# Opening of an eight-graph attention and GNN kernel reordered: first scores and value products among the last transposes, new instruction orders on every engine

## The chip, the cores and the metric

One core of a Trainium2 chip runs the whole program. The metric is device time in microseconds. The kernel before takes 1532.01 us (median of 3 runs, 1531.87 to 1532.17).

Five engines run side by side, each through its own list of instructions in order, and meet only at semaphores: PE (TensorE, matrix products), DVE (VectorE), ACT (ScalarE), POOL (GpSimd), SP (SyncE, which here issues nearly all DMAs).

## The reference, cut to what matters

Eight graphs with 1024 nodes and 256 features, each with a 1024 x 1024 adjacency `adj`. Four layers, each adding to x a function of h = relu(layernorm(x)):

```
weight = adj * exp((h Wq' + bq) (h Wk' + bk)');  x += (weight / rowsum) (h Wv' + bv)        # layer 0
x += (adj h) W1                                                                           # layer 1
x += relu([h, (adj h) / max(rowsum(adj), 1e-6)] W2')                                      # layer 2
alpha = adj * exp(leaky_relu(sj[None, :] + si[:, None] + ab)); T = alpha / rowsum         # layer 3
x += relu(h Wk[0] + T h Wk[1] + T T h Wk[2] + biases)
```

All products are wanted in float32 accuracy. The kernel splits each operand into a high part (`_hi`, a cast to fp32r) and a low part (`_lo`, the operand minus the high part) and adds three products: hi·hi, hi·lo, lo·hi.

## The kernel before, in words

The score product is rewritten: with M = Wq' Wk (made once, `m_product`), T = M h' + column bias, and scores = T' h'. A graph's first layer is then: normalise h (ACT `norm`, with mean and variance from DVE `stats` and 1/sqrt from POOL), transpose it on PE (`tr`, steps T0 to T7, one per block of 128 nodes), split it (ACT `ht`, DVE `ht`: step H), form T in four pieces (`t_product`, steps t0 to t3; t0 and t1 need blocks 0 to 3, t2 and t3 blocks 4 to 7), form the value product h Wv for each block (`pj`, J0 to J7), the scores (`score`, S0 to S15, 128 x 512 each), exponentiate (ACT `expo`, E), multiply by adj (DVE `product`, M), split (ACT then DVE `p_split`, P and L), and multiply with the values (`weigh`, W0 to W15). `split_adj` (A) splits the adjacency for layer 1, `right` (R) splits the value products.

Every engine's sequence is written out in strings of steps, a letter and a number each: `FIRST_*` for the opening that only graph 0 has, then, for each graph, `FIRST_LAYER_*`, `BLOCKS_*`, `WEIGHTS_*` and `LAST_*`. `LAST_*` already holds the statistics, transposes and T products of the next graph, so only graph 0 has an opening in which PE can't be busy. In `WEIGHTS_*` the letter V on PE (`weighed`, V0 to V7) multiplies the layer-3 weights; each V waits for its own split: E on ACT (exp), P on DVE (`product3`), W on ACT (high part) and W on DVE (low part, line 775). D and Y on DVE divide and read back the results.

The opening has extra work: PE's M0 and M1 (line 849) need wq_raw with the bias bq put in as an extra column by POOL (line 400); b and c (`column`) and o (`bias_sums`, line 871, which waits for the three small DVE operations of `biases`) make bias terms; POOL splits five weight matrices into high and low parts (lines 425 and 426), adds bv to the eight blocks of x (`add_bv`, line 414), and sums bk (lines 429 and 430). ACT issues the DMAs for Wk, Wq and bq, SP all others.

The names in the strings decide the order on an engine; semaphore waits inside each step decide when it may run.

Of the kernel before, what the change touches and what calls it, by code (L numbers as in the profile page):

```python
# [62 lines left out]
FIRST_LAYER_PE = ("J0 J1 S0 J2 S1 J3 S2 J4 S3 J5 W0 S4 J6 J7 W1 S5 W2 W3 S6 S7 W4 S8 S9 W5 W6 W7 S10 S11 S12 W8 W9 W10 "  # L63
                  "S13 W11 S14 S15 a0 W12 W13 a1 W14 W15 a2")
FIRST_LAYER_ACT = ("A0 A1 R0 E0 R1 R2 R3 E1 P0 R4 P1 E2 R5 E3 P2 R6 R7 P3 A2 E4 P4 E5 E6 E7 P5 P6 P7 A3 A4 E8 P8 E9 E10 "
                   "P9 P10 A5 N0 E11 B0 E12 P11 E13 A6 P12 P13 E14 A7 N1 B1 P14 N2 B2 E15 P15 N3 B3")
FIRST_LAYER_DVE = ("R0 R1 M0 R2 R3 M1 L0 A0 R4 R5 L1 M2 M3 A1 L2 L3 M4 L4 M5 R6 R7 A2 M6 M7 L5 L6 L7 A3 M8 A4 x0 s0 x1 "
                   "L8 M9 M10 s1 L9 L10 x2 M11 A5 L11 M12 M13 B0 x3 s2 M14 L12 s3 L13 L14 B1 B2 A6 M15 L15 A7 B3")
# [1107 lines left out]
```

## Time and profile before

| | |
|---|---|
| median of 3 runs | 1532.01 us |
| the profiled execution, its own time | 1531.73 us |
| its span, first to last instruction | 1529.9 us |
| PE busy | 1509.8 us (99% of the span) |
| DVE, ACT, POOL busy | 993.2, 793.5, 423.4 us (65%, 52%, 28%) |
| DMA | 88.79 MB, mean 58 GB/s |
| mean granted TensorE clock | 0.998 |

The profiled execution is 0.28 us below the median. Its span leaves out 1.8 us around the first and last instruction. PE is the only engine near its limit, so time can come only from three things: stretches in which PE stands idle, stretches in which it runs at a lower clock, and less PE work.

### The profile page before, as it was taken

Reading aid. Unit: us, or ns where it says so; the run is one execution under the profiler, and the core shown is the slowest. Engines: PE = TensorE matmul, PEld = TensorE weight load, DVE = VectorE, ACT = ScalarE, POOL = GpSimd, SP = SyncE. Lnnn points to the kernel's source line nnn. Section 1 sums busy time; section 2 is a strip of 40 time slices with the busy share of each in tenths; the row PEclk is TensorE's granted clock in tenths of the full one; section 3 lists DMA queues with packets and bytes.
Section 4 is the critical chain, followed back from the end, with each engine's and each line's share of the span. In section 5 each row is a group of like instructions: output and inputs, shape, how many; then the busy total and the mean of one; then the engine's idle time right before and its main releaser. Section 6 shows DMA issues by size and latency. Waiting matters only on the chain.

```text
span 1529.9 us, 27361 instructions
## 1 busy us (share of the span) xinstructions
PE 1509.8 (99%) x10268; PEld 1394.1 (91%) x10268; DVE 993.2 (65%) x2318; ACT 793.5 (52%) x1649; POOL 423.4 (28%) x888
## 2 busy tenths in 40 slices
PE   6999999999999999999999999999999999999999
PEld 5989999899998999989998899988999899998998
DVE  5755857567574676846767476674766648666474
ACT  4634746346464564545646365463745537455381
POOL 6132132321323223222323223132240322503211
PEclk9999999999999999999999999999999999999999
DMA  4210312103121031110312112220122202121021
GB/s 138 84 56 1 111 43 70 55 14 99 44 68 56 15 97 57 55 56 15 97 56 72 40 30 83 67 91 9 45 67 69 97 1 66 47 75 64 1 71 40
DMA packets 54978, 88.79 MB, mean 58 GB/s; under 512 B 3392, under 2 KB 21440, under 8 KB 54848
## 3 DMA queue, kind: packets, MB, share of 16 engines
q1 hardware_dynamic: 54160, 86.52, 17.2%
q8 instruction: 83, 1.36, 0.4%
q10 hardware_dynamic: 688, 0.53, 0.1%
q14 instruction: 47, 0.39, 0.1%
HBM read 78.65 MB, written 8.39 MB: 57 GB/s over the span
## 4 chain that ended last, share of the span: by engine, by line
PE 94%; DVE 4%; issue 1%; DMA 1%; ACT 1%; SPq 0%; POOL 0%; DVEq 0%; ACTq 0%; POOLq 0%
PE ps L875 31%; PE ps L877 30%; PE ps L876 30%; PE ps L893 3%; DVE a_work L768 2%; DVE a_lo L775 1%; PE ps L1070 0%; DMA adj_in<-adjT_dram 0%; DMA x_in<-x_dram 0%; PE ps L849 0%; DVE terms L719 0%; ACT a_work L559 0%; ACT a_hi L564 0%; DVE bn L631 0%; ACT terms L568 0%
## 5 line engine op out<-in xcount | busy, mean ns | idle before, releaser
L875 PE MATMUL ps<-r_hi,a_hi 128*128 128x258 f32 (+1 forms) x1536 | 438.8, 286 | 5.5 <-DVE a_lo L775 5.5
L877 PE MATMUL ps<-r_hi,a_lo 128*128 128x258 f32 (+1 forms) x1536 | 432.0, 281 | 0.0
L876 PE MATMUL ps<-r_lo,a_hi 128*128 128x256 f32 x1536 | 432.0, 281 | 0.0
L367 POOL TENSOR_SCALAR ve<-mv 128x1 f32<-128x1 f32 x248 | 57.1, 230 | 969.7 <-DVE mv L633 959.4
L875 PEld LDWEIGHTS ps<-r_hi,a_hi 128*128 128x128 f32 x1536 | 289.1, 188 | 9.3 <-issue 6.9
L876 PEld LDWEIGHTS ps<-r_lo,a_hi 128*128 128x128 f32 x1536 | 290.4, 189 | 2.3
L877 PEld LDWEIGHTS ps<-r_hi,a_lo 128*128 128x128 f32 x1536 | 290.2, 189 | 0.0
L471 ACT ACTIVATE h<-x,nmr,rstd 128x256 f32<-128x256 f32 x192 | 115.9, 604 | 182.2 <-POOL nmr L371 181.5
L637 DVE TENSOR_TENSOR ht_lo<-ps,ht_hi 128x256 fp32r<-128x256 f32 x192 | 75.9, 419 | 130.5 <-ACT ht_hi L476 130.4
L369 POOL TENSOR_TENSOR rstd<-ve,minus_half 128x1 f32<-128x1 f32 x248 | 145.2, 585 | 20.6
L875 PE MATMUL ps<-r_hi,p_hi 128*128 128x258 f32 x512 | 144.6, 282 | 0.0
L877 PE MATMUL ps<-r_hi,p_lo 128*128 128x258 f32 x512 | 144.3, 282 | 0.0
L876 PE MATMUL ps<-r_lo,p_hi 128*128 128x256 f32 x512 | 144.2, 282 | 0.0
L476 ACT CAST ht_hi<-ps 128x256 fp32r<-128x256 f32 x192 | 67.1, 380 | 136.0 <-PE ps L893 135.9
L536 ACT ACTIVATE p_work<-ps,g 128x512 f32<-128x512 f32 x128 | 88.0, 688 | 90.2 <-PE ps L877 90.1
L746 DVE TENSOR_TENSOR p_work<-p_work,adj_in 128x512 f32<-128x512 f32 x128 | 90.0, 708 | 53.7 <-ACT p_work L536 51.8
L768 DVE SCALAR_TENSOR_TENSOR a_work<-a_work,esj,adj_in 128x512 f32<-128x512 f32 x128 | 89.1, 748 | 21.1 <-ACT a_work L559 12.7
L371 POOL TENSOR_SCALAR nmr<-mv,rstd 128x1 f32<-128x1 f32 x248 | 94.7, 382 | 25.7
L875 PE MATMUL ps<-a_hi,r_hi 128*128 128x512 f32 x256 | 101.6, 397 | 0.0
L875 PE MATMUL ps<-ht_hi,t_hi 128*128 128x512 f32 x256 | 100.6, 393 | 0.8 <-DVE t_lo L782 0.8
L877 PE MATMUL ps<-a_hi,r_lo 128*128 128x512 f32 x256 | 100.9, 394 | 0.0
L876 PE MATMUL ps<-a_lo,r_hi 128*128 128x512 f32 x256 | 100.6, 393 | 0.0
(131 smaller groups left out, 3590.9 us busy)
## 6 DMA issues: line engine op xcount, KB each, us to landing
adj_in<-adjT_dram SPq DMA_DIRECT2D x128, 512.0 KB, 3.7
out_dram<-x SPq DMA_DIRECT2D x15, 512.0 KB, 2.9
x_in<-x_dram SPq DMA_DIRECT2D x7, 1024.0 KB, 5.6
x_in<-x_dram SPq DMA_DIRECT2D x4, 256.0 KB, 5.0
w_raw<-w_dram SPq DMA_DIRECT2D x1, 512.0 KB, 7.0
wk_raw<-wk_dram SPq DMA_DIRECT2D x1, 512.0 KB, 8.0
bk_raw<-bk_dram SPq DMA_DIRECT2D x1, 384.0 KB, 8.5
wk_raw<-wk_dram ACTq DMA_DIRECT2D x1, 256.0 KB, 3.9
```

The source lines that it names most:

```text
L367: gp.tensor_scalar(ve[:, j:j + 1], mv[:, j, 1:2], LN_EPS, 1.0, ALU.add, ALU.mult).then_inc(ve_done, 1)
L369: gp.tensor_tensor(rstd[:, j:j + 1], ve[:, j:j + 1], minus_half[:], ALU.pow).then_inc(rstd_done, 1)
L371: gp.tensor_scalar(nmr[:, j:j + 1], mv[:, j, 0:1], rstd[:, j:j + 1], -1.0, ALU.mult, ALU.mult).then_inc(nmr_done, 1)
L471: sc.activation(h[:, (q - 1) % HRING], src[:, j], ACT.Relu, bias=nmr[:, j:j + 1], scale=rstd[:, j:j + 1]).then_inc(h_done, 1)
L476: sc.copy(ht_hi[:, :, blk(j)], ps[:, tr_bank(l, j), 0:D].rearrange("p (a n) -> p a n", a=FB)).then_inc(hthi_done, 1)
L536: sc.activation(p_work[:, t % RING], ps[:, S_BANK + t % 2], ACT.Exp, bias=g[:, m:m + 1]).then_inc(exp_done, 1)
L637: ve_.tensor_tensor(ht_lo[:, :, blk(j)], ps[:, tr_bank(l, j), 0:D].rearrange("p (a n) -> p a n", a=FB), ht_hi[:, :, blk(j)].bitcast(F32), ...
L746: ve_.tensor_tensor(p_work[:, t % RING], p_work[:, t % RING], adj, ALU.mult).then_inc(mul_done, 1)
L768: ve_.scalar_tensor_tensor(out=a_work[:, m, n], in0=a_work[:, m, n], scalar=esj[:, m:m + 1], in1=adj_in[:, v % 2, m - mb.start], op0=ALU.m ...
L875: mm(out, a_hi_, b_hi, start=first, stop=False)
L876: mm(out[:, 0:b_lo.shape[-1]], a_hi_, b_lo, start=False, stop=False)
L877: return mm(out, a_lo_, b_hi, start=False, stop=last)
```

## The change

All PE products stay; their order changes.

- The opening of graph 0. PE's `FIRST_PE` now also holds J0 to J3, S0, S1 and S2 (written with a plus), set between the transposes T5 to T7 and the T products t2, t3. S0 needs only t0 and t1 now (`tlo_done` 2). The matching steps of ACT (R0 to R3, A0, E0, E1) and DVE (R0 to R3, M0, M1) move into their opening too; all of these are then left out of graph 0's `FIRST_LAYER_*`.
- The transposes of the opening use four PSUM banks (5, 4, 5, 4, 2, 3, 2, 3), and the bias columns move to banks 6 and 7, so T4 and T5 need not wait for an earlier block's split.
- DVE does all eight statistics before it splits M.
- ACT issues the DMA of bq first, before Wk and Wq. SP issues that of wv3 before the first adjacency block instead of after the second.
- POOL has an order string of its own. The four later weight splits (W1 to W4) now come before the eight additions of bv (b0 to b7), which came before them.
- Each of the strings for all eight graphs is rewritten. Only a few steps trade places in each.

```diff
-FIRST_PE = "M0 M1 T0 b0 b1 T1 o0 T2 T3 T4 J0 T5 t0 T6 T7 t1 J1 t2 t3 c0 c1"
-FIRST_DVE = "S0 S1 S2 S3 S4 M0 S5 S6 S7 M1 C0 B0 H0 G0 H1 H2 H3 H4 H5 H6 H7 t0 t1 t2 t3 V0"
+FIRST_PE = "M0 M1 T0 b0 T1 b1 c0 o0 T2 T3 c1 T4 t0 t1 +J0 T5 +J1 +S0 +J2 +J3 T6 T7 +S1 t2 t3 +S2"
+FIRST_ACT = "N0 N1 H0 N2 N3 H1 N4 H2 H3 H4 t0 N5 t1 +R0 N6 N7 +R1 +A0 H5 H6 H7 +R2 +R3 +E0 +E1 t2 t3"
+FIRST_DVE = ("S0 S1 S2 S3 S4 S5 S6 S7 M0 M1 C0 B0 H0 H1 G0 H2 H3 V0 t0 t1 +R0 H4 +R1 H5 H6 H7 +M0 +M1 t2 +R2 +R3 "
+             "t3")
+FIRST_POOL = "N0 N1 W0 N2 N3 W1 W2 W3 W4 b0 b1 b2 b3 b4 b5 b6 b7 K0"
-               "W0 P1 P2 W1 W2 P3 P4 W3 W4 P5 D0 Y0 W5 P6 P7 Y1 W6 Y2 Y3 W7")
+               "W0 P1 P2 W1 P3 W2 W3 P4 P5 W4 W5 D0 Y0 P6 P7 W6 Y1 Y2 Y3 W7")
-LAST_PE = "E0 E1 E2 E3 T0 T1 F4 F5 T2 T3 F6 T4 F7 T5 O4 T6 T7 O5 t0 t1 O6 t2 t3 O7"
+LAST_PE = "E0 E1 E2 T0 T1 E3 F4 F5 T2 T3 F6 F7 T4 T5 O4 T6 T7 O5 t0 t1 O6 O7 t2 t3"
...
         def tr_bank(l, j):
             if l == 0:
-                return (5, 4)[j % 2]
+                return (5, 4, 5, 4, 2, 3, 2, 3)[j]
+        COLUMN_BANKS = (6, 7)
...
+            sp.dma_start(wv3_raw[:], halves(wv3T_d)).then_inc(wv3_loaded, 16)
             load_adj(0, 0)
             sp.dma_start(bv_row[:], bv_d.partition_broadcast(P)).then_inc(bv_loaded, 16)
             load_adj(0, 1)
-            sp.dma_start(wv3_raw[:], halves(wv3T_d)).then_inc(wv3_loaded, 16)
...
+            for what, j in FIRST_POOL.split():
+                j = int(j)
+                if what == "N":
+                    rstds_first(range(2 * j, 2 * j + 2))
+                elif what == "W":
+                    split_weights(j)
+                elif what == "b":
+                    if j == 0:
+                        pool.wait_ge(bv_loaded, 16)
+                    add_bv(0, j)
...
+                (bq_raw[:], bq_d, bq_loaded),
                 (wk_raw[:], halves(Wk_d), qk_loaded), (wq_raw[:, :, 0:D], halves(Wq_d), qk_loaded),
-                (bq_raw[:], bq_d, bq_loaded),
...
             def score(i, t):
                 c, m = divmod(t, NB)
                 if t == 0:
+                    pe.wait_ge(tlo_done, i * 4 + 2)
+                elif t == (1 if i > 0 else BPC):
                     pe.wait_ge(tlo_done, i * 4 + 4)
+                if t == 0 and i > 0:
+                    pe.wait_ge(res_read, (i - 1) * RES + L3B + 5)
```

PE at the very start, before (M products, then transposes `ident,h`, bias columns, bias sums `bb,ones`, then the first value product):

```order
L849 MATMUL ps<-wq_raw,wk_raw 128x257 x4
L893 MATMUL ps<-ident,h 128x128 x2
L863 MATMUL ps<-bk_raw,wq_raw 128x1 x4
L893 MATMUL ps<-ident,h 128x128 x2
L871 MATMUL ps<-bb,ones 128x2 x2
L893 MATMUL ps<-ident,h 128x128 x6
L875 MATMUL ps<-wv_hi,ht_hi 128x258
```

The same place of the changed kernel:

```order
L869 MATMUL ps<-wq_raw,wk_raw 128x257 x4
L913 MATMUL ps<-ident,h 128x128 x2
L883 MATMUL ps<-bk_raw,wq_raw 128x1 x2
L913 MATMUL ps<-ident,h 128x128 x2
L883 MATMUL ps<-bk_raw,wq_raw 128x1 x2
L883 MATMUL ps<-aw_raw,wv_raw 128x2 x2
L891 MATMUL ps<-bb,ones 128x2 x2
L913 MATMUL ps<-ident,h 128x128 x4
L883 MATMUL ps<-aw_raw,wv_raw 128x2 x2
L913 MATMUL ps<-ident,h 128x128 x2
L895 MATMUL ps<-ht_hi,wm_hi 128x512
```

The columns from `aw_raw` came up from behind t3, and the first T product (`ht_hi,wm_hi`) now stands ahead of the first value product and of T5.

POOL in the opening, before (`x_in,bv_row` is the addition of bv, casts and subtractions of `w_raw` and `wk_raw` are the weight splits):

```order
L425 CAST wv_hi<-wv_raw 128x2x256
L426 TENSOR_TENSOR wv_lo<-wv_raw,wv_hi 128x2x256
L414 TENSOR_TENSOR x_in<-x_in,bv_row 128x256 x8
L425 CAST w_hi<-w_raw 128x512
L426 TENSOR_TENSOR w_lo<-w_raw,w_hi 128x512
```

The end of the same list in the changed kernel:

```order
L425 CAST wk_hi<-wk_raw 128x1024
L426 TENSOR_TENSOR wk_lo<-wk_raw,wk_hi 128x1024
L416 TENSOR_TENSOR x_in<-x_in,bv_row 128x256 x8
L441 TENSOR_TENSOR bk_two<-bk_raw 128x256
L442 TENSOR_TENSOR bk_row<-bk_two,bk_raw 128x256
```

The eight additions went from the front of the weight splits to behind them.

DVE in the layer-3 weights of every graph, before (`a_work<-a_work,esj,adj_in` is P, `a_lo<-a_work,a_hi` is W, `den`, `rden` are D0, `terms` is Y):

```order
L768 SCALAR_TENSOR_TENSOR a_work<-a_work,esj,adj_in 128x512 x2
L711 SCALAR_TENSOR_TENSOR den<-esi,ps 128x4
L714 RECIPROCAL rden<-den 128x4
L719 SCALAR_TENSOR_TENSOR terms<-ps,rden,terms 128x256
L775 TENSOR_TENSOR a_lo<-a_work,a_hi 128x2x512
L768 SCALAR_TENSOR_TENSOR a_work<-a_work,esj,adj_in 128x512 x4
L719 SCALAR_TENSOR_TENSOR terms<-ps,rden,terms 128x256
L775 TENSOR_TENSOR a_lo<-a_work,a_hi 128x2x512
```

And in the changed kernel:

```order
L790 TENSOR_TENSOR a_lo<-a_work,a_hi 128x2x512 x2
L726 SCALAR_TENSOR_TENSOR den<-esi,ps 128x4
L729 RECIPROCAL rden<-den 128x4
L734 SCALAR_TENSOR_TENSOR terms<-ps,rden,terms 128x256
L783 SCALAR_TENSOR_TENSOR a_work<-a_work,esj,adj_in 128x512 x4
L790 TENSOR_TENSOR a_lo<-a_work,a_hi 128x2x512
L734 SCALAR_TENSOR_TENSOR terms<-ps,rden,terms 128x256 x3
```

W5 went ahead of D0 and Y0, and W6 ahead of Y1.

## Rows read from the trace of the kernel before

**Rows 1.** Who PE waited for, whole span: us in total, times, longest

```profile
PE ps L849 <- POOL wq_raw L400: 7.3, 1, 7.3
PE ps L875 <- DVE a_lo L775: 5.5, 8, 0.7
```

**Rows 2.** Busy time by stretch: us, PE, PEld, DVE, ACT, POOL, PE clock, DMA

```profile
15.00:20.00 5.00, 3.90 (x16) 3.16 (x17) 2.50 (x10) 3.12 (x7) 4.67 (x8) 0.51 0.62 223
20.00:25.00 5.00, 5.00 (x26) 4.28 (x24) 2.31 (x5) 2.34 (x6) 4.92 (x7) 0.81 0.00 0
```

**Rows 3.** Timeline of PE, opening: start us, us busy, what, [idle before]

```profile
15.74 1.02 PE L871 MATMUL ps<-bb,ones 128*128 128x2 f32 x4 [3.04 <-DVE bb L805]
...
18.61 0.56 PE L875 MATMUL ps<-wv_hi,ht_hi 128*128 128x258 f32 x1
...
20.33 0.77 PE L875 MATMUL ps<-ht_hi,wm_hi 128*128 128x512 f32 x1
...
29.69 0.50 PE L875 MATMUL ps<-ht_hi,t_hi 128*128 128x512 f32 x1 [0.78 <-DVE t_lo L782]
...
38.33 0.29 PE L875 MATMUL ps<-r_hi,p_hi 128*128 128x258 f32 x1
...
42.61 0.28 PE L875 MATMUL ps<-r_hi,p_hi 128*128 128x258 f32 x1
```

**Rows 4.** Timeline of ACT's queue, issue of bq

```profile
1.76 0.49 ACTq L459 DMA_DIRECT2D bq_raw<-bq_dram  x1
```

**Rows 5.** Timeline of POOL, opening

```profile
7.00 0.19 POOL L400 COPY wq_raw<-bq_raw 128x2 f32<-128x2 f32 x1 [5.50 <-DVE mv L633]
...
17.65 5.54 POOL L414 TENSOR_TENSOR x_in<-x_in,bv_row 128x256 f32<-128x256 f32 x8
...
31.86 2.40 POOL L426 TENSOR_TENSOR wk_lo<-wk_raw,wk_hi 128x1024 fp32r<-128x1024 f32 x1
```

**Rows 6.** Timeline of DVE, opening

```profile
11.13 0.42 DVE L608 CAST wm_hi<-ps 128x256 fp32r<-128x256 f32 x1 [3.32 <-PE ps L849]
...
32.23 2.57 DVE L746 TENSOR_TENSOR p_work<-p_work,adj_in 128x512 f32<-128x512 f32 x1 [0.99 <-ACT p_work L536]
...
35.65 1.12 DVE L746 TENSOR_TENSOR p_work<-p_work,adj_in 128x512 f32<-128x512 f32 x1
36.69 0.68 DVE L750 TENSOR_TENSOR p_lo<-p_work,p_hi 128x512 fp32r<-128x512 f32 x1
37.29 1.21 DVE L758 TENSOR_TENSOR a_lo<-adj_in,a_hi 128x1024 fp32r<-128x1024 f32 x1
```

**Rows 7.** Timeline of SP's queue, last weight load

```profile
10.52 0.47 SPq L348 DMA_DIRECT2D bk_raw<-bk_dram  x1
```

**Rows 8.** The page's DMA issues: KB each, us from issue to landing

```profile
bk_raw<-bk_dram SPq DMA_DIRECT2D x1, 384.0 KB, 8.5
```

**Rows 9.** Timeline of PE, graph 0, end of V5 and start of V6

```profile
179.62 0.28 PE L877 MATMUL ps<-r_hi,a_lo 128*128 128x258 f32 x1
180.59 0.36 PE L875 MATMUL ps<-r_hi,a_hi 128*128 128x258 f32 x1 [0.69 <-DVE a_lo L775]
```

**Rows 10.** Timeline of DVE before V6

```profile
174.24 0.16 DVE L711 SCALAR_TENSOR_TENSOR den<-esi,ps 128x4 f32<-128x4 f32 x1 [1.68 <-PE ps L877]
...
175.05 1.22 DVE L775 TENSOR_TENSOR a_lo<-a_work,a_hi 128x1024 fp32r<-128x1024 f32 x1
176.18 2.74 DVE L768 SCALAR_TENSOR_TENSOR a_work<-a_work,esj,adj_in 128x512 f32<-128x512 f32 x4
178.83 0.48 DVE L719 SCALAR_TENSOR_TENSOR terms<-ps,rden,terms 128x256 f32<-128x256 f32 x1
179.23 1.22 DVE L775 TENSOR_TENSOR a_lo<-a_work,a_hi 128x1024 fp32r<-128x1024 f32 x1
```

**Rows 11.** Timeline of ACT before V6

```profile
173.55 2.56 ACT L559 ACTIVATE a_work<-si,sj 128x512 f32<-128x512 f32 x4
177.62 1.05 ACT L564 CAST a_hi<-a_work 128x1024 fp32r<-128x1024 f32 x1 [1.51 <-DVE a_work L768]
```

More of the change, by code:

```diff
@@ L55 @@
             L3B: (0, 1, 2, 3, 4, 6, 0, 1)}
[L63 to L68, printed above, removed]
@@ new lines @@
+FIRST_POOL = "N0 N1 W0 N2 N3 W1 W2 W3 W4 b0 b1 b2 b3 b4 b5 b6 b7 K0"
+EARLY_PE, EARLY_ACT, EARLY_DVE = ({step[1:] for step in order.split() if step[0] == "+"}
+                                  for order in (FIRST_PE, FIRST_ACT, FIRST_DVE))
+LAST_PE = "E0 E1 E2 T0 T1 E3 F4 F5 T2 T3 F6 F7 T4 T5 O4 T6 T7 O5 t0 t1 O6 O7 t2 t3"
+LAST_ACT = "K4 N0 N1 N2 K5 K6 N3 K7 H0 H1 H2 H3 N4 N5 H4 H5 N6 N7 H6 H7 t0 t1 t2 t3"
+LAST_DVE = ("S0 K0 K1 K2 K3 D4 S1 D6 S2 Y4 Y5 S3 Y6 Y7 S4 H0 H1 S5 H2 S6 S7 H3 H4 H5 H6 H7 X0 X1 X2 X3 t0 t1 X4 "
+            "X5 X6 X7 t2 t3")
@@ L580, in _ @@
                      "K": lambda i, l, j: g_split(i, j), "t": t_split}
-            for what, j in FIRST_ACT.split():
-                steps[what](0, 0, int(j))
+            for step in FIRST_ACT.split():
+                if step[0] == "+":
+                    first[step[1]](0, int(step[2:]))
+                else:
+                    steps[step[0]](0, 0, int(step[1]))
             for i in range(B):
                 for what, j in steps_of(FIRST_LAYER_ACT):
-                    if i > 0 or what != "R" or j > 1:
+                    if i > 0 or f"{what}{j}" not in EARLY_ACT:
                         first[what](i, j)
@@ L814, in more_columns @@
                 dve.wait_ge(setup_pe, 4)
[L815 to L816 removed]
+                split(wk2, lambda w: w[:, :, D:D + 2], ps[:, COLUMN_BANKS[1], 0:2 * FB].rearrange("p (a n) -> p a n", a=FB))
                 assert steps[0] == SETUP_V
[L819 to L821 removed]
+            first = {"R": lambda i, j: right(i, 0, j), "M": product, "L": p_split, "A": split_adj, "x": res0,
+                     "s": lambda i, j: stats(i, 1, j), "B": lambda i, j: h_split(i, 1, j)}
             ve_.memset(u[:, 0, 0:1], 0.0).then_inc(stored, 16)
+            for step in FIRST_DVE.split():
+                if step[0] == "+":
+                    first[step[1]](0, int(step[2:]))
+                else:
+                    {"S": stats, "H": ht, "t": t_split, "B": biases, "M": m_split, "C": columns,
+                     "G": g_bias, "V": more_columns}[step[0]](0, 0, int(step[1]))
             for i in range(B):
                 for what, j in steps_of(FIRST_LAYER_DVE):
[L825 to L826 removed]
+                    if i > 0 or f"{what}{j}" not in EARLY_DVE:
+                        first[what](i, j)
                 for what, j in BLOCKS_DVE.split():
@@ L861, in column @@
                 for ob in range(FB):
-                    bank, at_col = (2 + fb, 0) if k == 0 else (3, 2 + 2 * fb)
-                    last = mm(ps[:, bank, at_col:at_col + vec.shape[1]], w[:, ob, blk(fb)], vec[:, :, ob],
-                              start=ob == 0 and k == 0, stop=ob == 1, skip_group_check=True)
+                    at_col = fb * vec.shape[1]
+                    last = mm(ps[:, COLUMN_BANKS[k], at_col:at_col + vec.shape[1]], w[:, ob, blk(fb)], vec[:, :, ob],
+                              start=ob == 0 and fb == 0, stop=ob == 1, skip_group_check=True)
                 if fb == FB - 1:
@@ L870, in bias_sums @@
                 for ob in range(FB):
-                    last = mm(ps[:, 2, 8:10], ones[:], bb[:, :, ob], start=False, stop=ob == 1, skip_group_check=True)
+                    last = mm(ps[:, COLUMN_BANKS[0], 8:10], ones[:], bb[:, :, ob], start=False, stop=ob == 1, skip_group_check=True)
                 last.then_inc(setup_pe, 1)
@@ L1102, in weighed, with first_layer @@
                         agg(i, L3A, m, j)
-            for what, j in FIRST_PE.split():
-                j = int(j)
-                if what == "M":
+            def first_layer(i, what, j):
+                if what == "S":
+                    score(i, j)
+                elif what == "W":
+                    weigh(i, j)
+                elif what == "J":
+                    pj(i, 0, j)
+                else:
+                    for half in range(2):
+                        agg1(i, 0, half, j)
+            for step in FIRST_PE.split():
+                what, j = step[0], int(step[-1])
+                if what == "+":
+                    first_layer(0, step[1], j)
+                elif what == "M":
                     m_product(j)
@@ L1119, in _ @@
                 for what, j in steps_of(FIRST_LAYER_PE):
-                    if what == "S":
-                        score(i, j)
-                    elif what == "W":
-                        weigh(i, j)
-                    elif what == "J":
-                        if i > 0 or j > 1:
-                            pj(i, 0, j)
-                    else:
-                        for half in range(2):
-                            agg1(i, 0, half, j)
+                    if i > 0 or f"{what}{j}" not in EARLY_PE:
+                        first_layer(i, what, j)
                 run(i, 2, L1, BLOCKS_PE)
```

72 lines of the change are left out of this document (33 added, 39 removed).

## The prediction

> **What bounds the kernel now.** I read the page first: PE is busy for 99% of the span, and four of the five engines have spare time. So I went to the list of who PE waited for. The two longest are the start (7.3 us, once) and a wait of 0.7 us that comes back eight times, once per graph (5.5 us) [rows 1]; the timeline of the opening shows the next two, before the bias sums (3.04 us) and before the first score (0.78 us) [rows 3]. Together 16.6 us. Then the busy times by stretch: from 15 to 20 us the mean granted clock is 0.51, from 20 to 25 us 0.81 [rows 2]. The two levels are 0.5 and 1 (1.2 and 2.4 GHz), so it was low from about 15.1 to 21.9; behind that it is full. Nothing else in 1530 us can give time unless PE's work shrinks, and it does not: the same products are there, in another order. The reader is to see that the change has two separate sources, the opening (once) and the 0.7 us wait (eight times), and one thing that speaks against it.
>
> **The opening, what goes.** Every PE product that stood ahead of W0 (the first product with the values, at 38.33 [rows 3]) still stands ahead of it: M, the bias columns, T0 to T7, t0 to t3, S0 to S3, J0 to J5. So the start of W0 measures the opening, and only waits and clock can move it.
>
> The start: M waits for POOL's copy of bq at 7.00 [rows 5], and bq's DMA was the third on ACT's queue, issued at 1.76 [rows 4]. Issued first, it lands early, and M then waits for Wq, which is issued some 0.5 us later than now. I take M at 6.7: 0.6 us won (bounds 0 and 1).
>
> The bias sums: DVE starts splitting M at 11.13 [rows 6], goes through M0, three statistics, M1, C and B, and PE resumes at 15.74 [rows 3]. The three statistics now come before, in DVE's idle 3.32 us [rows 6]. What stays is four operations of 0.42 us like that at 11.13 and six small ones, which I put at 0.2 us each: 2.9 us. With M 0.6 us earlier the sums are ready at 10.5 + 2.9 = 13.4. PE has the first column of aw to do meanwhile. Its idle time there falls from 3.0 to about 1.0.
>
> T0 to t0: T4 waits for no split any more, and t0 comes right behind T4. The chain is then sums 13.4, T2, T3, split of block 3 at 15.6, t0 at 15.7, where t0 starts at 20.33 now [rows 3] with J0 and T5 ahead of it (from 18.61 on, 1.7 us of work at the low clock [rows 3]). That is 4.6 less 1.7, so 2.9 us so far. The first score's 0.78 us goes too, since S0 stands behind J0, T5 and J1 and needs only t0 and t1. The rest depends on the clock. It fell near 15.1 [rows 2] after PE had been idle from 12.7 on; a T product's first matmul, 512 columns, took 0.77 us at the low level, the score's first of the same size 0.50 at the high one [rows 3]. In the changed kernel the low stretch would meet the T products. If it ends at 18.5, W0 could start at 33.5; never low: 32.1; low till 21.9: 35.2. I take 33.5, 4.8 us won (bounds 3.1 and 6.2), if ACT and DVE keep up.
>
> **The opening, what comes.** They may not. DVE's product M0 took 2.57 us at 32.23 and M1 1.12 us at 35.65, where L0, of the same size, takes 0.68 [rows 6]. POOL was inside a subtraction of 2.40 us from 31.86 to 34.26 when M0 began [rows 5], and M0 ended 0.54 us behind it, about its own length. So a DVE operation that reads two tiles of SBUF waits for the POOL operation in progress to end. The subtractions that read PSUM show no such wait. Before, this cost nothing, because W0 came later than L0 anyhow (36.69 plus 0.68 is 37.37, against 38.33 [rows 3, 6]).
>
> Now POOL's weight splits wait for the last weights at 10.52 + 8.5 = 19.0 [rows 7, 8], take 11.1 us (now from 23.2, when the additions end, to 34.3 [rows 5]), so to 30.1, then come the eight additions (5.54 us for 8, 0.69 each [rows 5]) to 35.7 and the two sums of bk. DVE wants M0 from about 27 on. Take M0 at 27.6 (behind a cast), M1 behind the last subtraction at 30.6, then t2's split, R2, R3, t3's split (2.5 us), L0 done at 34.6 instead of 33.5. Between L0 and L1 DVE has A0, R4, M2, A1, M3 and L1, 5.0 us of its own (1.21 for each A, 0.68 for each M and L [rows 6], 0.55 for R4); PE had 4.28 us from W0 to W1 with W0, S4, J6 and J7 in it [rows 3], which makes W and S 1.4 us each and J 0.7, and now W0, J6, S4 and S5, 4.9 us. That is even without company. But each of the five that read SBUF twice can find one addition of 0.69 us running: up to 3.5 us before L1, and two more before L3. Worked through one by one, W3 comes 4 to 5 us later than it would with DVE unhindered. From below the cost is 0 (the two miss each other), from above 5. I take 3.3, since POOL itself is held up by DVE and the additions run out. Opening in sum: 4.8 - 3.3 = 1.5 us won, between -0.3 and 6.2.
>
> The Trainium skill has the rule for this on its page "SBUF — State Buffer", in the section on the two sides of SBUF: VectorE and GpSimd share a pair of ports under an exclusive lock, which whoever starts first holds for the whole instruction, and a VectorE operation takes part when it has two SBUF inputs. The rows agree (2.57 against 0.68 us). By the rule the casts hold it too, which no row here shows.
>
> **The eight waits.** V6 starts at 180.59; the product before it started at 179.62 and the usual distance is 0.12, so the wait costs 0.85 us [rows 9], in each of eight graphs 6.8 us. V6 waits for DVE's W6, which ran 179.23 to 180.45. Before it DVE had idled 1.68 us until 174.24 for V3, then D0, Y0, W5 at 175.05 (1.22), P6 and P7 from 176.18 to 178.92, Y1 (0.48) [rows 10]. In the new order W5 stands in front of D0, in the idle time, and Y1 stands behind W6. ACT's E6 and E7 end at 176.1 as now [rows 11]. So P6 can start at 175.1 instead of 176.18, and its pair end at 176.5; ACT's cast for W6 (1.05 us, begun at 177.62 now when P6 was done [rows 11]) at 176.6, done 177.6; P7 done 177.8; W6 177.8 to 179.0. V6 wants it at 179.74: 0.7 us to spare. Going through V0 to V5 in the same way I find each split ready 0.6 us or more before its V, the least at V4, where ACT's G5 and G6 now stand ahead of E4, and 0.9 us at V0, which moved ahead of G6. Gain taken: 6.8 us, bounds 0 (W6 still late) and 6.8.
>
> The other tables of the graph (first layer, blocks, last) had no wait of PE to lose. I cost them at nothing: PE's work hides all of DVE's 65% and ACT's 52%. The tightest place I find is S1 of the next graph. t2 and t3 went behind O7, directly ahead of S0. t3's split then takes one pass of 512 columns on ACT (0.64 us, a quarter of 2.56 [rows 11]) and one on DVE (0.69, a quarter of 2.74 [rows 10]), with some 0.4 us of hand-overs 1.75 us, against S0 and J0 with 2.1 us of PE work. That leaves 0.35 us. If that cover were gone, each us late costs 7 us in all.
>
> **Sum.** Profiled execution 1531.73, less 6.8 and 1.5: 1523.4. The median is 0.28 above the profiled one, so 1523.7.
>
> **Rivals.**
> 1. DVE and POOL miss each other in the opening. For it: the additions are short and POOL is held up as much as DVE. Against it: M0 and M1 both came out longer than L0 before [rows 6], with far less of POOL's work about. Then the opening gives 4.8: 1532.0 - 6.8 - 4.8 = 1520.4.
> 2. The change does not remove the wait at V6, or only moves it to another V. For it: ACT's E4 now comes 1 us later, and P4 to P7 hang on it; margins of 0.6 us are what my reading is worth. Then only the opening counts: 1530.5; with half of the wait left 1527.1.
> 3. Slower: t3's split is late for S1 in seven graphs. For it: only 0.35 us to spare, and T, t and S follow each other without other PE work. Against it: DVE has nothing else queued after X7 there. It decides from a lateness of 1.2 us at S1, which takes back the 8.3 us; at 1.8 us of lateness seven times it is 12.6 us, and 1536.3.
>
> **How the numbers follow.** Forecast 0.42, rival 1 0.20, rival 2 entirely 0.17 and by half 0.14, rival 3 0.07. The forecast's own range is 1522 to 1526.5, from the cost of the meetings with POOL. The range 1518.8 to 1529.5 takes in rival 1 with the full clock (1519.0) and most of rival 2. A difference of 0.2%, about 3.1 us, is what a measurement of this kernel can tell from none: faster than 1528.9 in the forecast, rival 1 and the half of rival 2, 0.76; the same 0.17; slower 0.07.
>
> **What would show it.** Right: in the list of PE's waits the eight entries on `a_lo` are gone; W0 starts near 34, and PE has a new idle stretch of 1 to 3 us on `p_lo` or `r_lo` before W1 to W3 in graph 0; DVE's products and splits there take 1.1 to 2.6 us; M starts near 6.7; PE's idle before the bias sums is about 1 us. Wrong: a wait of PE that comes back seven or eight times, at V4, V6 or S1; no stretched DVE operations (rival 1); or W0 near 38.

## The result, and the profile after

The changed kernel takes 1520.27 us (median of 4 runs, 1519.55 to 1520.67), the kernel before in the same comparison 1532.09 us: ratio 0.9923, 95% interval [0.9911, 0.9935]. The forecast was 1523.7 us (range 1518.8 to 1529.5). The profiled execution took 1519.55 us with a span of 1517.7 us, so the span is 12.2 us shorter than before's 1529.9.

First the list of who PE waited for (us in total, times, longest), complete, which answers to [rows 1]:

```profile
PE ps L869 <- DMA wq_raw<-wq_dram: 7.4, 1, 7.4
PE ps L895 <- DVE p_lo L765: 0.8, 1, 0.8
PE ps L895 <- DVE r_lo L661: 0.2, 1, 0.2
```

The eight entries on `a_lo` are gone. So are the waits before the bias sums and before the first score, and two new ones came in graph 0. PE's timeline in the opening (start, us busy, what, idle before), which answers to [rows 3]: M, bias sums, first T product, a product of t3, W0, J6, W1, and S6.

```profile
7.38 3.79 PE L869 MATMUL ps<-wq_raw,wk_raw 128*128 128x257 f32 x8 [7.38 <-DMA wq_raw<-wq_dram]
...
14.34 1.01 PE L891 MATMUL ps<-bb,ones 128*128 128x2 f32 x4
...
17.32 0.77 PE L895 MATMUL ps<-ht_hi,wm_hi 128*128 128x512 f32 x1
...
29.52 0.40 PE L895 MATMUL ps<-ht_hi,wm_hi 128*128 128x512 f32 x1
...
35.15 0.29 PE L895 MATMUL ps<-r_hi,p_hi 128*128 128x258 f32 x1
...
36.99 0.36 PE L895 MATMUL ps<-wv_hi,ht_hi 128*128 128x258 f32 x1 [0.23 <-DVE r_lo L661]
...
41.55 0.39 PE L895 MATMUL ps<-r_hi,p_hi 128*128 128x258 f32 x1 [0.84 <-DVE p_lo L765]
...
46.69 0.40 PE L895 MATMUL ps<-ht_hi,t_hi 128*128 128x512 f32 x1
```

By the start of S6, PE has done the same work in both kernels. S6 starts at 46.69 in the changed kernel; before, it started here:

```profile
48.30 0.39 PE L875 MATMUL ps<-ht_hi,t_hi 128*128 128x512 f32 x1
```

So the opening gave 1.6 us, and everything behind it 12.2 - 1.6 = 10.6 us.

DVE and POOL of the changed kernel in that stretch, which answer to [rows 5, 6]; first DVE (M0 and M1 in one row, L0, A0, A1, M3, then L1 and L2 in one row), then POOL (last subtraction, the eight additions, the sums of bk):

```profile
29.01 2.45 DVE L761 TENSOR_TENSOR p_work<-p_work,adj_in 128x512 f32<-128x512 f32 x2 [1.13 <-ACT p_work L548]
...
33.61 1.09 DVE L765 TENSOR_TENSOR p_lo<-p_work,p_hi 128x512 fp32r<-128x512 f32 x1
34.63 1.75 DVE L773 TENSOR_TENSOR a_lo<-adj_in,a_hi 128x1024 fp32r<-128x1024 f32 x1
...
37.45 1.75 DVE L773 TENSOR_TENSOR a_lo<-adj_in,a_hi 128x1024 fp32r<-128x1024 f32 x1
39.13 1.22 DVE L761 TENSOR_TENSOR p_work<-p_work,adj_in 128x512 f32<-128x512 f32 x1
40.27 1.82 DVE L765 TENSOR_TENSOR p_lo<-p_work,p_hi 128x512 fp32r<-128x512 f32 x2
```

```profile
27.36 2.40 POOL L426 TENSOR_TENSOR wk_lo<-wk_raw,wk_hi 128x1024 fp32r<-128x1024 f32 x1
29.84 8.28 POOL L416 TENSOR_TENSOR x_in<-x_in,bv_row 128x256 f32<-128x256 f32 x8
38.08 1.72 POOL L441 TENSOR_TENSOR bk_two<-bk_raw 128x256 f32<-128x256 f32 x1
39.88 1.07 POOL L442 TENSOR_TENSOR bk_row<-bk_two,bk_raw 128x256 f32<-128x256 f32 x1
```

Each DVE operation shown here takes 0.4 to 0.6 us more than its own 0.68 or 1.21 us (of the last row only L1 does, not L2), and POOL's additions take 8.28 us instead of 5.54 [rows 5]: each engine holds up the other in turn. L1 ends at 41.49, and W1 starts at 41.55.

Before V6 in graph 0, DVE (D0's first operation, P6 and P7 in one row, W6), to be held against [rows 10], and PE's V6 with no idle in front of it, against [rows 9]:

```profile
172.22 0.16 DVE L726 SCALAR_TENSOR_TENSOR den<-esi,ps 128x4 f32<-128x4 f32 x1
...
173.02 2.88 DVE L783 SCALAR_TENSOR_TENSOR a_work<-a_work,esj,adj_in 128x512 f32<-128x512 f32 x4
175.82 1.22 DVE L790 TENSOR_TENSOR a_lo<-a_work,a_hi 128x1024 fp32r<-128x1024 f32 x1
```

```profile
177.72 0.28 PE L895 MATMUL ps<-r_hi,a_hi 128*128 128x258 f32 x1
```

W6 ends at 177.04 and V6 starts at 177.72: 0.68 us to spare, where the forecast had worked out 0.7.

For a whole graph, S4 of graph 1 and of graph 7 serve as marks, six graphs apart. The changed kernel:

```profile
225.71 0.39 PE L895 MATMUL ps<-ht_hi,t_hi 128*128 128x512 f32 x1
...
1346.98 0.39 PE L895 MATMUL ps<-ht_hi,t_hi 128*128 128x512 f32 x1
```

and the kernel before:

```profile
227.99 0.39 PE L875 MATMUL ps<-ht_hi,t_hi 128*128 128x512 f32 x1
...
1357.16 0.39 PE L875 MATMUL ps<-ht_hi,t_hi 128*128 128x512 f32 x1
```

That is 186.88 us per graph after and 188.20 before: 1.32 us each, 10.5 us for eight, which accounts for the 10.6. The forecast had 0.85 each.

### The profile page after: what moved, and what is told of

Same layout as the page of the kernel before. It is cut to its first block, busy times and chain, and to the rows that moved or that the text cites. A ratio compares the mean times of both kernels' runs of the same rounds, so it can differ in the third digit from the quotient of the medians.

```text
span 1517.7 us, 27376 instructions
## 1 busy us (share of the span) xinstructions
PE 1506.1 (99%) x10268; PEld 1393.2 (92%) x10268; DVE 1000.8 (66%) x2318; ACT 789.9 (52%) x1649; POOL 421.1 (28%) x892
## 4 chain that ended last, share of the span: by engine, by line
PE 98%; DVE 1%; DMA 0%; ACT 0%; issue 0%; ACTq 0%; DVEq 0%
PE ps L895 32%; PE ps L897 31%; PE ps L896 31%; PE ps L913 3%; PE ps L1098 0%; DMA wq_raw<-wq_dram 0%; DVE p_work L761 0%; PE ps L869 0%; DVE a_lo L773 0%; DVE p_lo L765 0%; PE ps L883 0%; DVE t_lo L797 0%; PE ps L891 0%; ACTq L471 0%; DVE r_lo L661 0%
## 5 line engine op out<-in xcount | busy, mean ns | idle before, releaser
L896 PE MATMUL ps<-ht_lo,t_hi 128*128 128x512 f32 x256 | 100.3, 392 | 0.0
L897 PE MATMUL ps<-ht_hi,t_lo 128*128 128x512 f32 x256 | 99.7, 390 | 0.0
```

The source lines that it names most:

```text
L896: mm(out[:, 0:b_lo.shape[-1]], a_hi_, b_lo, start=False, stop=False)
L897: return mm(out, a_lo_, b_hi, start=False, stop=last)
```

## The experiments

Twelve kernels, in four comparisons, each beside the kernel before (1531.48 to 1532.15 us). The column us is the median of 4 or 5 runs; span, W0 and W1 (starts of these steps in graph 0) are those of the one profiled execution. Ratios are to the kernel before in the same comparison; the half width of every 95% interval is 0.0012 to 0.0014. For the changed kernel the ratio was 0.9923. Such a half width is 2 us, so every kernel here is told apart from the kernel before, but only run 4 from the changed kernel; the readings below go by the starts and lengths of steps in the traces.

| | edit, in short | us | ratio | span | W0 | W1 |
|---|---|---|---|---|---|---|
| 1 | warm products | 1519.7 | 0.9923 | 1517.7 | 34.76 | 41.52 |
| 2 | additions early | 1519.5 | 0.9919 | 1517.8 | 36.88 | 41.80 |
| 3 | before, two tables | 1523.0 | 0.9944 | 1522.1 | | |
| 4 | before, two steps | 1524.2 | 0.9951 | 1522.4 | | |
| 5 | POOL apart | 1518.9 | 0.9915 | 1517.1 | 34.73 | 39.64 |
| 6 | 5 and 1 | 1517.8 | 0.9906 | 1514.9 | 32.71 | 37.63 |
| 7 | 6 and fill of eight | 1516.8 | 0.9902 | 1514.8 | 32.43 | 37.35 |
| 8 | bq third again | 1519.6 | 0.9919 | 1517.8 | 35.46 | 41.63 |
| 9 | POOL woven | 1520.7 | 0.9929 | 1518.3 | 35.78 | 40.70 |
| 10 | 9, warm, fill of four | 1518.0 | 0.9911 | 1516.2 | 32.04 | 38.70 |
| 11 | 9 and E13 ahead of N1 | 1518.0 | 0.9912 | 1516.3 | 35.20 | 40.12 |
| 12 | all of it | 1516.2 | 0.9899 | 1514.5 | 32.11 | 37.35 |

**1. Warm products.** The changed kernel with products whose results nobody reads, ahead of M:

```
+            pe.wait_ge(setup_v, 5)
+            for _ in range(14):
+                mm(ps[:, 7, 0:P], ones[:], ones[:], start=True, stop=True)
```

> The changed kernel with 14 extra matmuls of ones by ones (128 columns, float32, into an unused bank) on PE before M, while it waits for the weights. Theory: TensorE's clock was at its low level from the start until 20.4 us in the changed kernel, although the page prints 1.00 there (its first clock record is that rise), so M at 0.5 us a record and the T products at 0.43 us each ran at half speed. Then the extra matmuls bring the clock up before M: M takes about 1.9 instead of 3.8 us, t0 about 1.4 instead of 2.7, W0 starts 2.5 to 4 us earlier than 35.15, and if DVE follows the kernel takes 1516.5 to 1518.5. Rival: M and the T products are slow for another reason (float32 passes, weight loads) or the page's 1.00 is true: then M and t0 keep their lengths and the time stays at 1520.3. Second rival: the clock does rise, but DVE, held up by POOL, sets W1 anyway: W1's wait of 0.84 us grows to 3 us and the time falls by under 1 us.

1519.7 us. PE's timeline, M and W1:

```profile
7.40 2.00 PE L869 MATMUL ps<-wq_raw,wk_raw 128*128 128x257 f32 x8
...
41.52 0.39 PE L895 MATMUL ps<-r_hi,p_hi 128*128 128x258 f32 x1 [0.82 <-DVE p_lo L765]
```

M takes 2.00 us instead of 3.79, so PE had run it at half its clock in the changed kernel (and before: 3.76 us). Yet W1 is where it was. M ended 1.8 us earlier and t0 started 2.1 us earlier, but the bias sums waited 1.67 us for DVE, and the clock fell at 13.68 and came back only at 20.51, so that from t0 to W0 PE took 19.6 us instead of 17.8. W0 is left with 0.4 us of gain where 2.5 to 4 were expected, and that turns into waiting (0.31 us at W0, 0.52 at J6, 0.82 at W1), since DVE sets W1. The clock theory was right for M. Of its rivals the second was right for the time, but not for the size of W1's wait, which did not grow to 3 us.

**2. Additions early.**

```
-FIRST_POOL = "N0 N1 W0 N2 N3 W1 W2 W3 W4 b0 b1 b2 b3 b4 b5 b6 b7 K0"
+FIRST_POOL = "N0 N1 W0 N2 N3 b0 b1 b2 b3 b4 W1 W2 b5 W3 W4 b6 b7 K0"
```

> The changed kernel with POOL's order in the opening b0 to b4 ahead of W1 (in its idle 4.6 us), b5 behind W2, b6 and b7 behind W4. Theory (DVE waits for the POOL operation in progress): A0, M2, A1, M3, L1 come back to 1.22 and 0.69 us; only M0 or M1 meets the last 2.40 us subtraction; PE's waits before J6 (0.23) and W1 (0.84) shrink by 0.6 to 1.1 us in sum, 1519.2 to 1519.7. Rival: those DVE operations are long for another reason than POOL, or W1 waits for ACT: lengths and time stay at 1520.3.

1519.5 us. L0, A0, M2, A1, M3, L1 take 0.67 to 0.69 and 1.22 us again, and PE waits nowhere between W0 and W3. But POOL's first additions, from 14.09 on, now stand beside DVE's small operations for the bias sums (DVE's timeline):

```profile
14.01 0.16 DVE L818 TENSOR_TENSOR bb<-bq_raw,bk_raw 128x2 f32<-128x2 f32 x1
14.21 0.62 DVE L819 TENSOR_TENSOR aws<-aw_raw 128x2 f32<-128x2 f32 x1
14.86 0.65 DVE L820 TENSOR_TENSOR bb<-bv_raw,aws 128x2 f32<-128x2 f32 x1
```

0.62 and 0.65 us for operations on two numbers per partition that take 0.16 otherwise. The bias sums wait 1.6 us, the clock falls at 16.55, and t0 and t1 both run at the low level (in the changed kernel t0 and the first product of t1). The mechanism is shown. The time is inside the 1519.2 to 1519.7 expected, but the span, 1517.8 us with M 0.4 us later, shows next to no gain: it is used up elsewhere.

**3 and 4. The tables of all graphs, on the kernel before.** Run 3 takes `BLOCKS_*` and `WEIGHTS_*` from the changed kernel. Run 4 moves two steps only:

```
-   P5 D0 Y0 W5 P6 P7 Y1 W6 Y2 Y3 W7
+   P5 W5 D0 Y0 P6 P7 W6 Y1 Y2 Y3 W7
```

> The kernel before with the BLOCKS and WEIGHTS strings (all engines) of the changed one, nothing else. Theory: the two strings bring 1.32 us per graph (V6's wait 0.94, and small pauses of 0.1 that no wait list names), 10.6 us in all, 1521.5. Rival: the 0.4 us per graph beyond V6 come from the first-layer and last strings or the opening: then 1524.5.

> The kernel before with two steps moved in DVE's WEIGHTS string: W5 ahead of D0 and Y0, W6 ahead of Y1. Theory (W6's chain alone makes the wait): W5 fills part of DVE's idle 1.68 us, P6 starts 0.3 us earlier, W6 ends about 0.7 us earlier, near 179.8 where V6 wants it at 179.74, so 0.7 to 0.9 us per graph are won, 1525.0 to 1526.5. Rival: the wait only moves to V7 or the next E0, because the same work stands on DVE: 1530 to 1532.

1523.0 and 1524.2 us. S4 of graphs 1 and 7 in run 4:

```profile
227.21 0.39 PE L875 MATMUL ps<-ht_hi,t_hi 128*128 128x512 f32 x1
...
1350.61 0.39 PE L875 MATMUL ps<-ht_hi,t_hi 128*128 128x512 f32 x1
```

187.23 us per graph: two moved steps give 0.96 of the 1.32 us, 7.7 us in all, and the wait did not move on to V7 as the rival had it. In run 3 the distance is 187.20, since it gains 0.30 us more in the blocks and the weights, and loses 0.27 us of it in the last phase, whose table it doesn't have (30.44 instead of 30.17 us; phases by the starts of their first PE steps). So its theory, 1.32 us per graph from these two strings alone, was 0.32 us too high. In the changed kernel, which has all strings, the last phase is back at 30.17 and the graph takes 186.88.

**8. bq third again.** The changed kernel with ACT's three DMAs in the old order.

> The changed kernel with the DMA of bq issued third on ACT's queue again, behind Wk and Wq, as before the change. The step of the forecast (bq first wins 0.6 us at the start): M at 7.9 us or later, 1520.9 us. What the changed kernel's trace says (M waited for Wq, 5.7 us from its issue): Wq lands 0.5 us earlier, POOL's copy of bq ends at 7.2, M starts at 7.2 to 7.4, 1520.3 us or a little less.

POOL's copy of bq and M (POOL's and PE's timelines):

```profile
7.14 0.19 POOL L405 COPY wq_raw<-bq_raw 128x2 f32<-128x2 f32 x1 [5.65 <-DMA bq_raw<-bq_dram]
7.48 0.77 PE L869 MATMUL ps<-wq_raw,wk_raw 128*128 128x257 f32 x1 [7.48 <-POOL wq_raw L405]
```

bq now lands last and M waits for it, where it had waited for Wq. M starts at 7.48, where five profiled executions with bq first and no warm products had it at 7.05 to 7.76. The order of these DMAs is worth nothing that can be told from that spread.

**5. POOL apart.** POOL's order string gets two steps that only wait: B0 for the bias sums' split, L4 for DVE's fourth low part.

```
+FIRST_POOL = "N0 N1 W0 N2 N3 B0 b0 b1 b2 b3 b4 b5 b6 b7 W1 W2 L4 W3 W4 K0"
...
+                elif what == "B":
+                    pool.wait_ge(setup_v, SETUP_BB)
+                elif what == "L":
+                    pool.wait_ge(plo_done, j)
```

> The changed kernel (1520.3 us) with POOL's work of the opening moved out of DVE's way: the eight additions of bv start once the bias sums are split (about 14.4 us) instead of at 29.84, then two weight splits, and the last two splits and the sums of bk wait for DVE's fourth low part (about 43 us). Theory (POOL's operations lengthen DVE's M0, M1, L0, A0, A1, M3 and L1 and so make PE wait): these take 0.68 and 1.21 us again, PE's waits of 0.23 and 0.84 us before J6 and W1 go, W1 starts at 40.5 instead of 41.55, and the time is 1519.2 us. Rival (ACT or PE's own order sets W1): lengths normal, W1 unchanged, 1520.3 us.

1518.9 us. From W0 to W1 PE takes 4.91 us, in the changed kernel 6.40: the meetings with POOL cost 1.5 us at W1 (the two waits that are listed, 1.07 us together, and what PE loses around each). M0 and M1 did not come back to their own lengths, against the theory: 2.62 us for the two, beside the split of w2. And the last splits, now at 42 to 48 us, meet DVE there. DVE's L4 and the next product, and PE's S9:

```profile
44.64 1.52 DVE L769 TENSOR_TENSOR p_lo<-p_work,p_hi 128x512 fp32r<-128x512 f32 x1
...
47.44 1.52 DVE L765 TENSOR_TENSOR p_work<-p_work,adj_in 128x512 f32<-128x512 f32 x1 [0.83 <-ACT p_work L552]
```

```profile
51.36 0.50 PE L899 MATMUL ps<-ht_hi,t_hi 128*128 128x512 f32 x1 [0.96 <-ACT p_work L552]
```

S6 starts 2.0 us earlier than in the changed kernel (M 0.3 us of it), but the span is only 0.6 us shorter: most of what W1 gained is given back at S9, by the same mechanism in another place.

**6 and 7. The clock as well.** Run 6 is run 5 with the 14 warm products; run 7 adds eight such products ahead of the bias sums:

```
             def bias_sums():
+                for _ in range(8):
+                    mm(ps[:, 3, 0:P], ones[:], ones[:], start=True, stop=True)
```

> The same POOL order as in the run before, and 14 products of ones by ones into an unused bank ahead of M, so that PE is busy before M. With the warm products alone M took 2.0 us instead of 3.8, but W1 stayed at 41.5 us behind DVE. Theory (two limits one behind the other: PE's clock in the opening, then DVE held up by POOL): with both taken away W0 starts at 34.4, W1 at 39.7 without a wait, and the time is 1518.4 us. Rival (a third limit, ACT's exponentials and high parts, holds W1): W1 at 40.5 or later, 1519.2 us or more.

> As the run before, with eight more products of ones by ones between the first column of aw and the bias sums, where PE idles for 1.67 us before its clock falls. Theory (the clock falls because PE idles there): no fall in the clock's records, t0 and t1 take 1.5 us each instead of 2.9 and 2.8, W0 starts at about 31.5, and the time is 1515.5 us; if ACT or DVE then hold up W0 or W1, as they would with M0 at 25 while POOL splits w2, 1517 us. Rival (the clock falls whatever stands there): t0 still 2.9 us, 1518.4 us.

1517.8 us and 1516.8 us, against 1518.4 and 1515.5 (1517 if DVE or ACT held up W0) expected. With POOL out of the way the warm products do move W1 (37.63), and all four runs lie below the five of run 5 (1516.78 to 1518.36, against 1518.48 to 1519.74). In run 7 the clock's records show no fall in the opening, and t0's products are short. PE's timeline:

```profile
16.07 0.47 PE L901 MATMUL ps<-ht_hi,wm_hi 128*128 128x512 f32 x1 [0.58 <-DVE wk_hi L627]
```

(0.77 at the start of t0 in the changed kernel.) The fill was too long: the sums came a microsecond after they could, and t0 had to wait for DVE. In run 6's profiled execution, too, only t0 had been slow (2.7 us; t1 took 1.45). Of 2.9 us expected from holding the clock 0.1 us shows in the span and 0.9 in the medians, so the worth of the fill stays open within the spread of the runs.

**9, 10. POOL woven.** Against run 5:

```
-FIRST_POOL = "... B0 b0 b1 b2 b3 b4 b5 b6 b7 W1 W2 L4 W3 W4 K0"
+FIRST_POOL = "... B0 b0 b1 b2 b3 b4 W1 b5 W2 b6 b7 W3 W4 L6 K0"
```

Run 10 is the same with 14 warm products and a fill of four.

> The changed kernel with POOL's opening woven so that no operation of POOL stands beside DVE's L0 to M7: additions of blocks 0 to 4 behind the bias sums, then split w1, addition 5, split w2, additions 6 and 7, the splits of wk2 and wk10 (done by about 32.5 us, while DVE reads PSUM), and the two sums of bk behind DVE's sixth low part (about 50 us). With the last two splits at 42 to 48.4 us W1 had come 1.9 us earlier than in the changed kernel, but S9 waited 0.96 us for ACT, since DVE's L4 and M5 took 1.5 and 1.2 us instead of 0.68. Theory (that wait is the same contention in another place): L4 and M5 take 0.68 us, S9 has no wait, the span is 1.0 us shorter (1516.1 where M starts at 7.05), the time 1517.9 us. Rival (S9 waits for ACT's own queue once W1 is early): wait of about 1 us stays, 1518.9 us.

> The POOL order of the run before, with 14 products of ones by ones ahead of M and four (not eight) ahead of the bias sums. With eight, the clock stayed up, t0 took 1.5 us, but the bias sums came 1 us after they could, and t0 started at 16.07. Theory: with four the clock still stays up, t0 starts at 15.1, W0 at 31.5, S9 has no wait: 1 us from the fill and 1 us from POOL less than the 1516.8 of the run with eight, 1514.9 us. Rivals: the clock falls, since PE idles for some 0.1 us more (then t0 takes 2.9 us and the time is 1516.5), or DVE's M0, at 25.4 while POOL is at w2 and wk2, holds up W0 (1515.9).

1520.7 and 1518.0 us, both 3 us behind what was expected. M5 and L4 take 0.69 us again and S9 doesn't wait, as the theory wanted. POOL's last subtraction now stands where DVE reads PSUM, and DVE's operations there keep their lengths (0.74, 0.20 and 0.41 us). The split of t2 on DVE, and the subtraction:

```profile
31.71 0.74 DVE L801 SCALAR_TENSOR_TENSOR t_lo<-ps,tc,t_hi 128x512 fp32r<-128x512 f32 x1
```

```profile
31.32 2.74 POOL L426 TENSOR_TENSOR wk_lo<-wk_raw,wk_hi 128x1024 fp32r<-128x1024 f32 x1
```

But two other places gave way. In run 9 S15 waits for E13, and E13 stands behind N1, which waits for POOL. First ACT's timeline, N1 and E13, then PE's S15:

```profile
67.81 0.60 ACT L487 ACTIVATE h<-x,nmr,rstd 128x256 f32<-128x256 f32 x1 [1.92 <-POOL nmr L376]
...
68.75 0.68 ACT L552 ACTIVATE p_work<-ps,g 128x512 f32<-128x512 f32 x1
```

```profile
69.49 0.50 PE L899 MATMUL ps<-ht_hi,t_hi 128*128 128x512 f32 x1 [1.08 <-ACT p_work L552]
```

POOL's three small operations for block 1, in the same run, while DVE runs A5 and A6 (2.36 us for the two from 63.63 on), L11 and M12:

```profile
63.85 1.06 POOL L372 TENSOR_SCALAR ve<-mv 128x1 f32<-128x1 f32 x1
64.99 1.42 POOL L374 TENSOR_TENSOR rstd<-ve,minus_half 128x1 f32<-128x1 f32 x1
66.52 1.26 POOL L376 TENSOR_SCALAR nmr<-mv,rstd 128x1 f32<-128x1 f32 x1
```

For block 2, when DVE runs no such operation, the same three take 0.19, 0.55 and 0.27 us. POOL is held up by DVE as DVE is by POOL. In run 10 DVE's A0 met the subtraction of wk10 (DVE, then POOL):

```profile
29.95 1.25 DVE L769 TENSOR_TENSOR p_lo<-p_work,p_hi 128x512 fp32r<-128x512 f32 x1
31.12 3.43 DVE L777 TENSOR_TENSOR a_lo<-adj_in,a_hi 128x1024 fp32r<-128x1024 f32 x1
```

```profile
29.61 1.04 POOL L425 CAST wk_hi<-wk_raw 128x1024 fp32r<-128x1024 f32 x1
30.73 2.73 POOL L426 TENSOR_TENSOR wk_lo<-wk_raw,wk_hi 128x1024 fp32r<-128x1024 f32 x1
```

A0 ends 1.1 us after the subtraction, about its own length, and J6 waits 1.5 us. L0 ends 0.55 us after the cast.

**11 and 12.** Run 11 is run 9 with one edit in ACT's table of every graph:

```
-  ... E12 N0 B0 N1 B1 E13 P12 ...
+  ... E12 N0 B0 E13 N1 B1 P12 ...
```

Run 12 has that, 14 warm products, a fill of four, and `B0 b0 b1 b2 b3 b4 W1 W2 W3 W4 L6 K0 b5 b6 b7` on POOL.

> The kernel with POOL's opening woven (1520.7 us) had lost the wait at S9 but got one of 1.08 us at S15 in graph 0: ACT's E13, which S15 needs, stood behind N1, and N1 waited 1.9 us for POOL's statistics of block 1, whose operations took 1.1 to 1.4 us instead of 0.2 to 0.6 while DVE split the adjacency (A5, A6). One edit against that kernel: on ACT E13 stands ahead of N1 and B1, in every graph. Theory (the same port between DVE and POOL, this time with POOL held up, and ACT passing it on): S15 has no wait, the span is 1517.2 us, the time 1519.6 us. Rival (the order of ACT only moves the wait, to W11 or to the transposes of the next layer): 1520.7 us.

> All that the runs before point to: 14 products of ones by ones ahead of M and four ahead of the bias sums; POOL: additions 0 to 4, the four splits in a row (18.9 to 30), the sums of bk and additions 5 to 7 behind DVE's sixth low part; E13 ahead of N1 on ACT. Against the run with the woven order and four products (1518.0 us): J6 waits no more for 1.5 us (A0 had taken 3.4 us beside the split of wk10), S15 no more for 1.1 us, so 1515.4 us. Rivals: M0 at 26 us, held up behind the split of wk10 till 30, delays L0 and W0 by 1 us (1516.4); or the clock falls in the opening (1517).

Run 11: 1518.0 us (1517.19 to 1519.94), and the list of PE's waits is down to one:

```profile
PE ps L873 <- DMA wq_raw<-wq_dram: 7.6, 1, 7.6
```

Its span is 1.4 us shorter than the changed kernel's, with M 0.2 us later: 1.6 us for the meetings with POOL that PE felt, all places together (M0 and M1 still take 2.27 us for the two). Against run 9 it is 2.7 us faster. The S15 theory accounts for 1.1 of that; the other 1.6 us were not expected. In run 9's profiled execution the bias sums waited 1.2 us, in run 11's not at all, which is not part of the edit. Run 12: 1516.2 us (1515.75 to 1516.70), against 1515.4 expected. It has 0.92 us of waiting left at W7, since additions 5 to 7 at 48 to 52.6 us meet A3, A4 and L7. Its runs lie below all of the changed kernel's (1519.55 to 1520.67), though in that comparison the kernel before, too, was 0.6 us faster, and the two intervals just touch (0.9886 to 0.9913, 0.9911 to 0.9935). It has the lowest median here, with run 7 at 1516.8 not told apart from it.

## Why the prediction was right, and by how much it was off

The time came out 3.4 us under the forecast, inside the range, and 0.1 us from rival 1 (1520.4). That closeness is chance: rival 1's mechanism, no meetings of DVE and POOL, is not what happened. Between the two spans the forecast had 8.3 us of gain and 12.2 were measured; some 0.4 us less shows in the median, since it lay 0.7 us above the profiled execution and not 0.28. Point by point:

- **The eight waits: right.** Gone, with the worked-out slack of 0.7 us (0.68 measured). Rival 2 fell. The size was under: run 4 prices W5 and W6 alone at 0.96 us per graph where the forecast took 0.85, which was the pause in start times less one usual distance. The products after such a pause may be the rest (V6's own first took 0.36 us instead of 0.28 [rows 9]), which no run isolates.
- **The other tables "at nothing": wrong, and the larger part of the miss.** The blocks gained 0.19 us per graph (48.20 to 48.01 us) and the weights 0.20 beyond what run 4 has (54.90 before, 53.97 in run 4, 53.77 after), together some 2.8 us for eight. No wait of PE in the list named it, and the forecast read only that list. What makes it up was not tested. In the starts of PE's steps in graph 3, ten steps of the blocks took 0.08 to 0.11 us more than others of their kind before, and eight do after the change.
- **Rival 3, t3 late for S1: did not occur.** No wait at S1 in any graph.
- **The clock at the start: misread.** The forecast took the clock for full ahead of 15.1 us, and so gave only waits and the stretch from 15.1 to 21.9 a chance to be shortened. M ran at the low level in both kernels (3.76 and 3.79 us, 2.00 in run 1). Both kernels paid it, so it does not enter the gain.
- **The start, 0.6 us: wrong.** M started at 7.38, at 7.33 before. bq lands by 3.2 now, but Wq, queued behind it, lands just before 7.4. Run 8 shows that the order makes no difference.
- **The bias sums: half right.** Idle time fell from 3.0 to 0.07 us, not because the sums came at 13.4 (they came at 14.34) but because PE's work ahead of them ran slowly.
- **W0 at 33.5: came at 35.15.** Of 4.8 us forecast 3.2 came. The miss lies ahead of t0, which started at 17.32 instead of 15.7: 0.7 us is the start of M, 0.2 us the sums, and 0.7 us what stands between sums and t0, which took 3.0 us instead of 2.3 at the low clock. From t0 to W0 PE took 17.8 us, as forecast.
- **Meetings with POOL, 3.3 us: right in kind and place, too large.** A wait before W1 on `p_lo`, one on `r_lo` before J6, stretched operations: as forecast. Runs 5 and 11 price it at 1.5 and 1.6 us, not all of it in the same places. Most operations met one addition, at some 0.5 us each instead of the 0.69 allowed, and behind W1 there was slack: no wait before W3.
- **Opening in sum: 1.5 forecast, 1.6 measured.** That these agree is luck: two terms were too large, of opposite sign, 3.2 - 1.5 instead of 4.8 - 3.3 (the difference, 1.7, is 0.1 above what S6 shows).

The mis-sized term is thus the gain per graph: 6.8 us forecast, 10.6 us measured, of which 7.7 are the two steps and 2.8 the other moves.

Of what holds the two engines up, the forecast said that no row showed casts of POOL taking part. Run 10 does: L0 took 1.25 us beside a cast of 1.04 us that had begun 0.3 us earlier, and ended 0.55 us behind it. The Trainium skill, "SBUF — State Buffer", section "SBUF: two separate sides", says that whichever of the two starts first has the shared ports for its whole instruction and the other blocks fully; by that rule L0, A0 (3.43 us) and POOL's statistics (1.26 us instead of 0.27) are one case, and these traces agree.

## What to carry to other kernels

When two engines hold each other up, moving the meeting moves the wait: PE's was at W1 in the changed kernel, at the bias sums in run 2, at S9 in run 5, at S15 in run 9, at J6 in run 10 and at W7 in run 12; only run 11's list has none but that for the start. So the one engine's long operations are to be laid where the other reads PSUM, as in run 9, and the whole stretch read again after each move. Where the list of waits shows one pause per loop, price it by the distance between loop marks, not by the pause: it came to 0.96 us for a pause of 0.69 to 0.85, and small moves elsewhere gave another 0.36 us that no list named. In an opening, take away the limits in the order in which they bind: warm products alone gave nothing while DVE set W1, and 1.1 us in the medians (2.2 in the profiled spans) once it did not.

## What was not expected of the hardware

- **A granted clock of 1.00 that was not there.** The busy times by stretch (us, PE, PEld, DVE, ACT, POOL, granted clock, DMA) of the changed kernel:

```profile
7.00:11.00 4.00, 3.62 (x9) 2.77 (x10) 2.09 (x8) 0.79 (x2) 3.05 (x7) 1.00 0.83 269
15.00:20.00 5.00, 5.00 (x18) 4.25 (x19) 1.40 (x7) 1.12 (x3) 1.27 (x2) 1.00 0.58 214
```

  and of run 1:

```profile
7.00:11.00 4.00, 4.00 (x29) 3.58 (x27) 3.22 (x11) 2.13 (x6) 2.87 (x5) 1.00 0.94 281
15.00:20.00 5.00, 5.00 (x13) 3.79 (x12) 1.02 (x4) 1.55 (x3) 1.30 (x2) 0.50 0.52 193
```

  All three stretches at 1.00 look alike, but M took 3.79 us in the changed kernel and 2.00 us in run 1, and t0 2.7 us at 1.00 in the changed kernel, as long as at 0.50 in run 1. In the changed kernel's trace the clock's first record is the rise at 20.44 us, and there the products shorten (t1's first takes 0.59 us, the next 0.40); ahead of the first record the view prints 1.00, though the lengths say low. In run 1 the first record is a rise at 6.86 us, ahead of M. So ahead of the first record the length of the products tells the clock. The Trainium skill, "TensorE: Matmul & The Clock Gate", Part 1, gives the low level as the default of an idle array; with that, 2.4 GHz begins at the first rise, and M's 3.79 us agrees.
- The stretch in which the clock is low lies elsewhere from one execution to the next: falls were at 13.68, 15.31 and 16.55 us in runs 1, 9 and 2, while in the changed kernel and in runs 5 and 11 the first rise came only at 20 to 21 us, and no fall followed in the opening. The runs of one kernel spread by up to 2.8 us; whether the clock makes that spread was not tested. Differences under 1 us between runs 5 to 12 are left open.
- DVE operations on two numbers per partition are not too small to be held up by POOL: 0.62 and 0.65 us instead of 0.16 in run 2.
